# The scan's input term as six fp32r passes over a split u and a split B

### Which function is being tuned?

```python
h = (x - mu) * rsqrt(var + 1e-05) * ln_w + ln_b
data, gate = split(h @ W_in)                     # 384 channels each
conv = sum(xp[:, j:j + seq, :] * conv_w[:, j] for j in range(3))
u = silu(conv)
Bu = einsum('bti,si->tbs', u, Bm)                # the scan's input term: 16 states, 384 channels
def step(state, bu_t):
    s = state @ M + bu_t
    return (s, s)
_, states = scan(step, 0, Bu)
y = einsum('tbs,is->bti', states, Cm)
x = x + ga * (x1 + sigmoid(gate) * y @ W_out)
...                                              # router, q/k/v by the experts, attention, output by the experts
```

### What does the change do?

u is split into a rounded high half (ScalarE, over the place of `cv`) and the rest (GpSimd in the loop and for block 1, VectorE for block 0, in place over u). B is split once, its halves side by side in 32 weight columns. Six fp32r matmuls replace three float32 ones, at step 51 in place of 49. Two halves of 16 rows come out; both go to DRAM and come back as two tiles that VectorE adds ahead of the scan.

```diff
-        PE_TRANSPOSE_N2, ..., PE_LOGITS, PE_BU = 19, 24, 27, 31, 40, 44, 49
+        PE_TRANSPOSE_N2, ..., PE_LOGITS, PE_BU = 19, 24, 27, 31, 40, 44, 51
...
 def scan_load(i, p):
-    sp.dma_start(scan_s[0][:], bu_dram[bass.ds(i * 2 + p, 1)].rearrange("a p t -> p (a t)")).then_inc(scan_in, 16)
+    for l, part in enumerate((scan_s[0], scan_low)):
+        sp.dma_start(part[:], bu_dram[i * 2 + p, :, l * S:(l + 1) * S, :]).then_inc(scan_in, 16)
...
 # GpSimd
 def conv_out(i, p):
     pool.wait_ge(csig_ready, upto(i, p, 1, 1))
-    nc.gpsimd.tensor_tensor(sg, sg, cv, ALU.mult).then_inc(u_ready, 1)
+    nc.gpsimd.tensor_tensor(sg, sg, cv, ALU.mult).then_inc(u_full, 1)
+def low_input(i, p):
+    pool.wait_ge(u_hi_ready, upto(i, p, 1, 1))
+    nc.gpsimd.tensor_tensor(u_lo, sg, u_hi.bitcast(F32), ALU.subtract).then_inc(u_ready, 1)
...
     if ahead >= 2:                  # in the loop
         conv_out(*a)
+        low_input(*a)
         residual(*a)
...
     conv_out(0, 1)                  # in the prologue
+    low_input(0, 1)
     second_norm(0, 0)
...
 # ScalarE
+def high_input(i, p):
+    act.wait_ge(u_full, upto(i, p, 1, 1))
+    nc.scalar.copy(u_hi, sg).then_inc(u_hi_ready, 1)
 def bu_store(i, p):
-    nc.scalar.copy(bu[:], ps[0:S, X1, :]).then_inc(bu_ready, 1)
+    nc.scalar.copy(bu[:], ps[0:2 * S, X1, :]).then_inc(bu_ready, 1)
...
     conv_sigmoid(0, 0)
+    high_input(0, 0)
     split_w(3, 6)
...
     conv_sigmoid(0, 1)
     gates_out(0, 1)
+    high_input(0, 1)
     split_w(12, 14)
     bu_store(0, 1)
...
 # VectorE
 def carry_in(i, p):
-    dve.wait_ge(scan_in, upto(i, p, 16, 16))
+    dve.wait_ge(scan_in, upto(i, p, 32, 32))
+    tt(scan_s[0][:], scan_s[0][:], scan_low[:], ALU.add).then_inc(bu_joined, 1)
...
     dve.wait_ge(csig_ready, 1)      # block 0, in the prologue
-    tt(sg, sg, cv, ALU.mult).then_inc(u_ready, 1)
+    tt(sg, sg, cv, ALU.mult).then_inc(u_full, 1)
+    dve.wait_ge(u_hi_ready, 1)
+    tt(u_lo, sg, u_hi.bitcast(F32), ALU.subtract).then_inc(u_ready, 1)
     for n in range(1, 4):
         norm_piece(n, 0, 1)
...
 # TensorE, input_term
-for f in range(FI):
-    ins = nc.tensor.matmul(ps[:, X1, :], bmt[:, f * S:f * S + P], sg[:, f, :],
-                           start=(f == 0), stop=(f == FI - 1))
+for n, part in enumerate((u_hi, u_lo)):
+    for f in range(FI):
+        ins = nc.tensor.matmul(ps[:, X1, :], bmt[:, f * 2 * S:f * 2 * S + P], part[:, f, :],
+                               start=(n == 0 and f == 0), stop=(n == 1 and f == FI - 1))
```

More of the change, by code:

```diff
@@ L45, in adaln_block_kernel @@
     o_dram = nc.dram_tensor("o_scratch", (2, P, E, C), F32).ap()
-    bu_dram = nc.dram_tensor("bu_scratch", (NB, P, GT), F32).ap()
+    bu_dram = nc.dram_tensor("bu_scratch", (NB, BT // GT, 2 * S, GT), F32).ap()
     st_dram = nc.dram_tensor("state_scratch", (2, NB, P, GT), F32).ap()
@@ L142, in adaln_block_kernel @@
         q_lo = memory_kv[:, 2 * N:2 * N + 2 * BT].rearrange("p (q n) -> p q n", q=2)
+        u_hi, u_lo = (memory_kv[:, at:at + FI * BT].rearrange("p (f n) -> p f n", f=FI)
+                      for at in (6 * X2_COLS, 2 * X2_COLS))
         xt = carve([TT, C])
@@ L149, in adaln_block_kernel @@
         x2 = carve([TT, C])
-        gy = carve([FI, BT])
+        cv_at = taken[0]
+        cv = carve([FI, BT])
         h2t = carve([KC, BT])
@@ L153, in adaln_block_kernel @@
         data = carve([FI, BT + TAPS - 1])
-        cv = carve([FI, BT])
+        gy = carve([FI, BT])
         wmod_ld = carve([KC, 6 * C], at=wmod_at)
@@ L161, in adaln_block_kernel @@
         w_third = carve([KC, 3, H], at=6 * X2_COLS + FI * BT)
-        assert 2 * N <= taken[0]
+        assert 2 * N <= taken[0] and cv_at == 6 * X2_COLS
         memory_r = sb("memory_r", [P, 4 * INNER * KC + 4 * KC * BT], F32R)
@@ L200, in adaln_block_kernel @@
         cw = sb("cw", [P, FI, TAPS])
-        bmt = sb("bmt", [P, (FI - 1) * S + P])
+        bmt = sb("bmt", [P, (FI - 1) * 2 * S + P], F32R)
         bst = sb("bst", [P, 3, TT, 6])
@@ L208, in adaln_block_kernel @@
         scan_s = [sb("scan_a", [P, GT]), sb("scan_b", [P, GT])]
+        scan_low = sb("scan_low", [P, GT])
+        bm_ld = scan_s[1][:, 0:FI * S].rearrange("p (f s) -> p f s", s=S)
+        bm_parts = bmt[:, 0:FI * 2 * S].rearrange("p (f s) -> p f s", s=2 * S)
         carry = sb("carry", [P, 1])
@@ L211, in adaln_block_kernel @@
         st_parts = sb("st_parts", [P, BT], F32R)
-        bu = sb("bu", [S, BT])
+        bu = sb("bu", [2 * S, BT])
         w_staged = [wst[:, 0], wst[:, 1], w_third]
@@ L234, in adaln_block_kernel @@
         params_in = sem("params_in")
-        zeroed = sem("zeroed")
         a_in = sem("a_in")
@@ L244, in adaln_block_kernel @@
         pool_const = sem("pool_const")
-        sig_ready = sem("sig_ready")
-        win_hi_ready = sem("win_hi_ready")
-        cm_hi_ready = sem("cm_hi_ready")
+        act_const = sem("act_const")
         pre_dve = sem("pre_dve")
@@ L273, in adaln_block_kernel @@
         csig_ready = sem("csig_ready")
+        u_full = sem("u_full")
+        u_hi_ready = sem("u_hi_ready")
         u_ready = sem("u_ready")
+        bu_joined = sem("bu_joined")
         r_ready = sem("r_ready")
@@ L335, in adaln_block_kernel @@
         N_PARAMS = 10
+        ZEROED, ONES, IDENT = 1, 2, 3
+        C_SIG, WIN_HI, CM_HI, BM_HI = 1, 2, 3, 4
         MAX_FROM, MAX_EARLY = 8, TT * (KG - 1)
@@ L350, in adaln_block_kernel @@
         SCAN_AT = {1 + 2 * k: k for k in range(SCAN)}
-        PE_TRANSPOSE_N2, PE_Y, PE_OUT, PE_PROJECT, PE_TRANSPOSE_H2, PE_LOGITS, PE_BU = 19, 24, 27, 31, 40, 44, 49
+        PE_TRANSPOSE_N2, PE_Y, PE_OUT, PE_PROJECT, PE_TRANSPOSE_H2, PE_LOGITS, PE_BU = 19, 24, 27, 31, 40, 44, 51
         DVE_PIECES = {
@@ L391, in _ @@
                     (cw[:], conv_w.rearrange("(f p) j -> p f j", p=P)),
-                    (bmt[:, 0:FI * S].rearrange("p (f s) -> p f s", s=S), bm_t.rearrange("(f p) s -> p f s", p=P)),
+                    (bm_ld, bm_t.rearrange("(f p) s -> p f s", p=P)),
                     (wout[:], w_out.rearrange("(f p) n -> p f n", p=P)),
@@ L395, in _ @@
                 assert len(params) == N_PARAMS
-                sp.wait_ge(zeroed, 1)
+                sp.wait_ge(pool_const, ZEROED)
                 for dst, src in params:
@@ L414, in scan_load @@
                     wait(sp, s_parts_ready, upto(i, p, 1, 0))
-                    sp.dma_start(scan_s[0][:], bu_dram[bass.ds(i * 2 + p, 1)].rearrange("a p t -> p (a t)")
-                                 ).then_inc(scan_in, 16)
+                    for l, part in enumerate((scan_s[0], scan_low)):
+                        sp.dma_start(part[:], bu_dram[i * 2 + p, :, l * S:(l + 1) * S, :]).then_inc(scan_in, 16)
                 def states_round(i, p):
@@ L507, in _ @@
                 nc.gpsimd.memset(powers_t, 0.0)
-                nc.gpsimd.memset(bmt[:], 0.0)
+                nc.gpsimd.memset(bmt[:].bitcast(F32), 0.0)
                 nc.gpsimd.memset(st_parts[:].bitcast(F32), 0.0)
                 nc.gpsimd.memset(cm_parts[:].bitcast(F32), 0.0)
-                nc.gpsimd.memset(powers[:], 0.0).then_inc(zeroed, 1)
+                nc.gpsimd.memset(powers[:], 0.0).then_inc(pool_const, 1)
                 nc.gpsimd.memset(minus_half[:], -0.5)
@@ L515, in _ @@
                 nc.gpsimd.memset(ones_f[:], 1.0).then_inc(pool_const, 1)
-                pool.wait_ge(pool_const, 1)
+                pool.wait_ge(pool_const, ONES)
                 nc.gpsimd.affine_select(out=ident[:], in_=ones_f[:], compare_op=ALU.is_equal, fill=0.0, base=0,
@@ L640, in _ @@
                 act.wait_ge(cond_in, 16)
-                nc.scalar.activation(c_sig[:], c_col[:], ACT.Sigmoid).then_inc(sig_ready, 1)
+                nc.scalar.activation(c_sig[:], c_col[:], ACT.Sigmoid).then_inc(act_const, 1)
                 act.wait_ge(win_in, 16)
-                nc.scalar.copy(win_hi, win).then_inc(win_hi_ready, 1)
+                nc.scalar.copy(win_hi, win).then_inc(act_const, 1)
                 act.wait_ge(mod_mm, 2)
@@ L646, in _ @@
                 nc.scalar.copy(modv[:, 2], ps[:, X1, 0:C]).then_inc(mod_copied, 1)
-                act.wait_ge(pool_const, 2)
+                act.wait_ge(pool_const, IDENT)
                 nc.scalar.copy(ones_r[:], ones_f[:])
@@ L650, in _ @@
                 nc.scalar.activation(sig_gates[:], sig_gates[:], ACT.Sigmoid)
-                act.wait_ge(zeroed, 1)
-                nc.scalar.copy(cm_parts[0:3 * S, :], cm_ld).then_inc(cm_hi_ready, 1)
+                act.wait_ge(pool_const, ZEROED)
+                nc.scalar.copy(cm_parts[0:3 * S, :], cm_ld).then_inc(act_const, 1)
+                nc.scalar.copy(bm_parts[:, :, 0:S], bm_ld).then_inc(act_const, 1)
                 def split_w(e0, e1):
@@ L674, in data_out @@
                     wait(act, conv_ready, upto(i, p, 1, 0))
-                    wait(act, u_ready, upto(i, p, 1, 0))
+                    wait(act, bu_mm, upto(i, p, 1, 0))
                     if first:
@@ L709, in bu_store @@
```

(47 more changed lines are left out.)

### What did one profiled run look like?

How to read it: one execution, slowest core, us unless ns; L and a number is a source line. 1 busy time by engine, 2 the same in 40 slices (tenths; PEclk the granted TensorE clock), 3 DMA queues, 4 the chain that set the end, 5 groups by cost and what they waited for, 6 DMA issues and landing times. The chain is left out here.

```text
span 1462.0 us, 20853 instructions
## 1 busy us (share of the span) xinstructions
PE 1381.4 (94%) x6880; PEld 1212.9 (83%) x6880; DVE 1152.2 (79%) x2185; ACT 679.0 (46%) x1345; POOL 714.0 (49%) x633
## 2 busy tenths in 40 slices
PE   5578999999999999999999899999999999999997
PEld 3458989999999999999999777878787878878775
DVE  5758586785876868767667688989999999999865
ACT  3340221302213022130001189888888888888983
POOL 3221131301313113121014167888888898989897
PEclk8688999999999999999999989999999999999998
DMA  4230110011100111000126440010100000000000
GB/s 136 71 97 15 31 38 27 26 39 30 38 27 26 38 30 38 27 26 24 52 84 204 134 152 15 8 37 9 37 8 22 24 15 29 15 30 15 15 15 22
DMA packets 84668, 63.24 MB, mean 43 GB/s; under 512 B 15520, under 2 KB 77392, under 8 KB 84304
## 3 DMA queue, kind: packets, MB, share of 16 engines
q1 hardware_dynamic: 56656, 46.69, 10.2%
q10 hardware_dynamic: 27904, 15.21, 3.6%
HBM read 36.72 MB, written 25.17 MB: 42 GB/s over the span
## 5 line engine op out<-in xcount | busy, mean ns | idle before, releaser
L1425 PE MATMUL ps<-w_hi,memory_r 128*128 128x384 f32 x2048 | 568.0, 343 | 5.8 <-DVE w_lo L858 2.8
L1217 DVE SCALAR_TENSOR_TENSOR wst<-ps,w_cur,wst 128x384 f32<-128x384 f32 x480 | 294.8, 614 | 175.0 <-PE ps L1425 163.6
L1425 PEld LDWEIGHTS ps<-w_hi,memory_r 128*128 128x128 f32 x2048 | 376.0, 189 | 9.9 <-DVE w_lo L858 2.9
L1643 POOL TENSOR_TENSOR memory_rest<-memory_rest,pf 128x512 f32<-128x512 f32 x248 | 346.5, 1397 | 65.9 <-ACT pf L1745 57.5
L1425 PE MATMUL ps<-w_lo,memory_r 128*128 128x384 f32 x1024 | 344.4, 336 | 0.0
L1810 DVE TENSOR_TENSOR p_lo<-pf,p_hi 128x512 fp32r<-128x512 f32 x256 | 282.4, 1103 | 38.3 <-ACT p_hi L1747 37.1
L1425 PEld LDWEIGHTS ps<-w_lo,memory_r 128*128 128x128 f32 x1024 | 194.0, 189 | 4.7 <-issue 1.4
L1745 ACT ACTIVATE pf<-ps 128x512 f32<-128x512 f32 x256 | 153.2, 598 | 70.4 <-PE ps L1917 63.4
L1705 ACT COPY ps<-shift_rows 128x512 f32<-128x512 f32 x256 | 152.8, 597 | 5.9
L1747 ACT ACTIVATE p_hi<-ps 128x512 fp32r<-128x512 f32 x256 | 152.0, 594 | 0.0
L1792 DVE TENSOR_REDUCE mx<-ps 128x1 f32<-128x512 f32 x224 | 147.5, 678 | 1.2 <-PE ps L1908 1.2
(11 more groups left out here) (213 smaller groups left out, 2112.4 us busy)
## 6 DMA issues: line engine op xcount, KB each, us to landing
qk_scratch<-wst ACTq DMA_DIRECT2D x56, 128.0 KB, 2.2
memory<-in_x SPq DMA_DIRECT2D x8, 512.0 KB, 4.1
x_scratch<-memory SPq DMA_DIRECT2D x8, 512.0 KB, 2.9
o_scratch<-memory_rest SPq DMA_DIRECT2D x16, 256.0 KB, 3.0
x2b<-x_scratch SPq DMA_DIRECT2D x32, 128.0 KB, 2.2
out_x<-memory_rest SPq DMA_DIRECT2D x32, 128.0 KB, 1.7
v_scratch<-wst ACTq DMA_DIRECT2D x60, 64.0 KB, 1.8
memory_r<-qk_scratch SPq DMA_DIRECT2D x9, 256.0 KB, 4.4
```

The lines of the kernel that those rows point to most:

```text
L1217: nc.vector.scalar_tensor_tensor(out=dst, in0=src, scalar=w, in1=dst, op0=ALU.mult, op1=ALU.add).then_inc(moe_acc, 1)
L1425: ins = nc.tensor.matmul(ps[:, s % MOE_BANKS, 0:H3], x_part[p][:, k, rows], w_part[:, k, e].rearrange("p t h -> p (t h)"), start=(k == 0 a ...
L1643: nc.gpsimd.tensor_tensor(p_sum[:, p], p_sum[:, p], pf[:, j % PB], ALU.add).then_inc(p_summed, 1)
```

### How fast was the old version?

| | before |
|---|---|
| time, median of 3 | 1463.84 us |
| the profiled execution | 1463.74 us |
| its span | 1462.0 us, mean granted TensorE clock 0.973 |
| prologue ends (first expert matmul of the loop) | 111.94 us |
| one expert step in the loop (574.02 to 575.06 us) | 1.04 us |
| input term, TensorE instructions | 48 (two for each float32 matmul), median 592 ns |
| share of the span TensorE, VectorE, GpSimd, ScalarE are busy | 94%, 79%, 49%, 46% |

### Did it help?

New time over old: 1.0218, so slower.

The changed kernel takes 1495.63 us (median of 4 runs, 1493.31 to 1496.03) against 1463.89 us before: the ratio is 1.0218, with a 95% interval of 1.0206 to 1.0230. That is 32 us slower, where the forecast had 5.

A forecast was written before the change was run, and what follows sets the result against it. TensorE was taken to set the loop's time and a chain of latencies the prologue's. The terms -7.5 + 3 + 0.5 + 8 gave about +4 to +5 us, so 1468.5 us, range 1462 to 1474.

The forecast's parts named there:

- the subtraction was priced only as a delay of u: Loop: GpSimd's subtraction, 2.9 to 3.5 us after ScalarE's copy, makes u's low half ready at about 569.1 to 569.7 us.
- the sign of the loop: Loop: faster on balance, 7.5 us removed on TensorE against about 3 us of waits and 0.5 us of joining additions.
- Saving on TensorE: Loop: six fp32r passes, about 1.3 us, replace float32 instructions of about 2.58 us; 6 x 1.25 = 7.5 us removed.
- The wait ahead of the input term: Loop, step 51: TensorE stands still for u's late low half, 0.3 to 0.9 us per block, 2 to 5 in all.
- The prologue: Before the loop: longer latency chain, about +4 us for block 0 and +4 for block 1's subtraction delaying block 0's second norm.
- The join ahead of the scan: VectorE's addition of the input term's two halves ahead of each scan: perhaps half a microsecond in all.

### Why was the prediction wrong?

The main cause of the 32 us: in each block of the loop GpSimd's new subtraction of 3.46 us, which makes the low half of u, together with the two GpSimd operations that it pushes back, runs just when VectorE has small instructions of the router to do, and holds them (0.2 us became 3.50, 2.38 and 2.40 us). They stand in VectorE's order ahead of the sums that empty the four PSUM banks of the expert matmuls. For 8.2 us VectorE makes no such sum; TensorE runs out of banks and waits 2.5 us per block, 16.4 us in the loop by the profile, where before it was 1.0. With that subtraction left out of the loop the kernel took 1466.6 us in place of 1495.6; with the input term kept about as late by ScalarE alone, and no subtraction on GpSimd, 1470.7 us; with the router's pieces moved two steps later on VectorE and all else kept, 1482.2 us.

So of the 29 us that the subtraction costs in the loop, about 4 to 8 are lateness of u (kept late by ScalarE alone, with waits of 4.2 us, the kernel lost 4.1 us; the waits for u in the changed kernel are 7.7). The rest is put down to the hold, with the falls of the clock that its pauses bring, and most of it can be counted: 15.4 us more of waits for sums and 7.7 us of waits for u, with about 1.7 us for each of two stretches at the lower clock, make 26.5. About 2 us are not assigned.

Point by point:

- **The step that failed: the subtraction was priced only as a delay of u.** The forecast took GpSimd's 2.9 to 3.5 us as time until the input term can start, and as nothing else. What it does to VectorE was left out, though the trace of the kernel before showed it: a subtraction of 64 columns that takes 0.22 us elsewhere took 2.48 us under a GpSimd operation. The largest term of the loop was missing, and with it the sign of the loop: -4 us forecast, +24.3 measured. The forecast leaned to slower only by its 8 us for the prologue; that the whole came out slower is, as far as the loop goes, luck.
- **Saving on TensorE**, forecast 1.25 us a block: 1.05, read from the loop's period without the subtraction (91.53 against 92.58 us). The size was nearly right. The forecast gave the six passes of 512 columns 1.3 us, judged from six passes of 384 columns in 1.04 us; by columns that makes 1.39, and the trace has about 1.48 (the next expert matmul starts at 595.90 us, the first pass at 594.42).
- **The wait ahead of the input term**, forecast 0.3 to 0.9 us a block: 1.35 in five of the six blocks and 0.87 in the first, 7.7 us in all. The subtraction took 3.46 us, as the upper bound had it; what was not foreseen is that the multiplication ahead of it took 3.51 us in place of 2.90.
- **The prologue**, forecast +8 us: the first expert matmul comes 8.4 us later. The size held, its path in part. For block 0 it was, as forecast, the copy, the subtraction on VectorE and the join: ahead of anything that block 1's subtraction delays, VectorE's last norm step comes 3.6 us later (98.32 in place of 94.71). For block 1 the forecast named the second norm behind GpSimd's subtraction, 8 us later with half of it absorbed. It came 11.4 us later (107.5 in place of 96.1), 3.6 of them from block 0; but what ended last was block 1's input term behind the same subtraction, which kept the transposes on TensorE until 109.89 us, 0.6 us longer than the norm did.
- **The join ahead of the scan**, forecast 0.5 us: VectorE's addition of the input term's two halves takes 0.22 us each time. What it costs TensorE is in the time of 1466.6 us without the subtraction and can't be seen apart there.
- **The clock**, not in the forecast. In two of the loop's blocks TensorE, after its pauses, ran at 1.2 GHz, the lower of its two levels, for some microseconds: the granted clock from 600 to 608 us is 0.79, and expert passes follow each other at 0.32 us there in place of 0.17. That is 8 x 0.21 = 1.7 us for each such stretch. With the input term moved two steps back, behind the pause, TensorE paused for 5.55 us at a stretch, the clock fell to 0.73 over the 8 us behind it, and the kernel took 1510.3 us.

The forecast's 1468.5 us is, within a few microseconds, the time of the kernel without the subtraction in the loop (1466.6 us, and 1470.7 us with u kept late by ScalarE). Its terms described that kernel, and one mechanism was not among them.

### What carries over to other kernels?

Before work is given to GpSimd because it is idle, look in the timeline at what VectorE does in that very stretch: an instruction of 0.2 us that reads two SBUF operands can last as long as the GpSimd operation that it falls under (3.50 us here), and everything behind it in VectorE's order waits too. Look for small VectorE instructions with long durations in the kernel before; they show where the two engines already collide. And a wait that TensorE spends ahead of one piece may be a part of a longer one behind it: moving the input term two steps back gained nothing here (1510.3 us in place of 1495.6), and lost the work that had filled the hold.

### What did the runs show that was not expected?

- Held VectorE instructions come in a row: each of GpSimd's three operations, started back to back, caught the next VectorE instruction that reads two SBUF operands or runs as a tensor-scalar operation (3.50, 2.38, 2.40 us), with the one of 0.21 us in the gap of 0.17 us between two of them.
- The multiplication of u on GpSimd, the same instruction on the same shapes, took 2.90 us before and 3.51 us in the loop of each of the kernels with the changed layout, also with the subtraction left out. What differs for it is the place in SBUF of one of its two factors, the convolution's result (`cv`); that the place is the cause was not tried by itself.
